# Own-slot values picked by a predicated copy, one spread product per head group, and a new order, in a four-layer kernel

### What is the reference?

```python
logits = x @ router_w + router_b
probs = jax.nn.softmax(logits, axis=-1)
_, top2 = jax.lax.top_k(probs, 2)                 # 2 of E = 4 experts a token
for e in range(e_total):
    member = (top2 == e).any(-1)
    w_tok = jnp.where(member, probs[..., e], 0.0)
    ...                                            # xg, wg: the tokens, those of expert e first
    q = (xg @ wq[e] + bq[e]).reshape(b, s, h, hd)  # k and v likewise; 16 heads of 8
    att = jnp.einsum('bqhd,bkhd->bhqk', q, k) * sm_scale
    att = jnp.where(validg[:, None, None, :], att, -1000000000.0)
    att = jax.nn.softmax(att, axis=-1)
    y = jnp.einsum('bhqk,bkhd->bqhd', att, v).reshape(b, s, d)
    y = y @ wo[e] + bo[e]
    out = out.at[bidx, order].add(wg[..., None] * y)
```

### What does the change do?

The value copy on ScalarE now moves slot 0 alone into `own`, and a new VectorE call, once for each pair of groups, overwrites `own` with slot 1 where the mask of slot 1 is set, reading it from PSUM. The spread matrix has a one for both slots, so that one product per group gives the weight of whichever slot a partition has; it fills one bank in place of two. The multiply then covers 512 columns in place of 1024 and writes what `moe_out` reads; the GpSimd addition is gone. The PSUM bank of the values is released by the new call, not by the ScalarE copy. The lists of calls of all engines are in a new order, with other banks.

```diff
-                ps = take("pv", (b, gp), at, (s["pv_s"], 2 * b + gp + 1))
+                ps = take("pv", (b, gp), at, (s["own_s"], 2 * b + gp + 1))
...
             def moe_spread(b, at):
                 pe.wait_ge(s["rw_s"], b + 1)
-                ps = take_pair(at, (s["a_s"], b + 1))
-                home["e", b] = at
+                ps = take("e", b, at, (s["a_s"], b + 1))
                 for g in range(G):
-                    for slot in range(2):
-                        to = (g % 2) * 2 * P + slot * P
-                        last = mm(ps[:, g // 2, to:to + P], spread_rows[:, 4 * slot + g].rearrange("p h d -> p (h d)"),
-                                  w_rec[:], start=True, stop=True)
+                    last = mm(ps[:, g * P:(g + 1) * P], spread_rows[:, g].rearrange("p h d -> p (h d)"), w_rec[:],
+                              start=True, stop=True)
...
             def moe_out(b, at):
-                pe.wait_ge(s["asum_s"], b + 1)
+                pe.wait_ge(s["a_s"], b + 1)
...
-            def moe_asum(b):
-                pool.wait_ge(s["a_s"], b + 1)
-                if b >= 1:
-                    pool.wait_ge(s["y_ps"], b)
-                pool.tensor_tensor(a_sum[:], a_sb[:, :, 0, :], a_sb[:, :, 1, :], ALU.add).then_inc(s["asum_s"], 1)
...
             # moe_values on ScalarE
-                copy(pv_sb[:, 2 * gp:2 * gp + 2].rearrange("p g t -> p (g t)"), bank[home["pv", (b, gp)]]).then_inc(s["pv_s"], 1)
+                copy(own[:, 2 * gp:2 * gp + 2, :], bank[home["pv", (b, gp)]].rearrange("p (g w t) -> p g w t", g=2, w=2)[:, :, 0, :]
+                     ).then_inc(s["pv_s"], 1)
...
+            def moe_pick(b, gp):
+                dve.wait_ge(s["pv_s"], 2 * b + gp + 1)
+                dve.copy_predicated(own[:, 2 * gp:2 * gp + 2, :], selT[:, b, 1, :].bitcast(U16).unsqueeze(1).to_broadcast([P, 2, P]),
+                                    bank[home["pv", (b, gp)]].rearrange("p (g w t) -> p g w t", g=2, w=2)[:, :, 1, :]
+                                    ).then_inc(s["own_s"], 1)
+
             def moe_attended(b):
                 dve.wait_ge(s["e_ps"], b + 1)
-                dve.wait_ge(s["pv_s"], 2 * b + 2)
-                if b >= 1:
-                    dve.wait_ge(s["asum_s"], b)
-                dve.tensor_tensor(a_sb[:].rearrange("p g w t -> p (g w t)"), pair_row[home["e", b]],
-                                  pv_sb[:].rearrange("p g t -> p (g t)"), ALU.mult).then_inc(s["a_s"], 1)
+                dve.wait_ge(s["own_s"], 2 * b + 2)
+                if b >= 1:
+                    dve.wait_ge(s["y_ps"], b)
+                dve.tensor_tensor(a_sum[:].rearrange("p g t -> p (g t)"), bank[home["e", b]],
+                                  own[:].rearrange("p g t -> p (g t)"), ALU.mult).then_inc(s["a_s"], 1)
```

More of the change, by code:

```diff
@@ L8 @@
 I32 = mybir.dt.int32
+U16 = mybir.dt.uint16
 ALU = mybir.AluOpType
@@ L53, in mixed_layers_kernel @@
         sums, den_rows = sb("sums", [P, G, R]), sb("den_rows", [P, 8, G, 8])
-        spread_rows = sb("spread_rows", [P, 8, H, HD])
+        spread_rows = sb("spread_rows", [P, G, H, HD])
         head_mask, shift_col, bias_col = sb("head_mask", [P, G]), sb("shift_col", [P, G]), sb("bias_col", [P, G])
@@ L102, in mixed_layers_kernel @@
         comb, mv = sb("comb", [P, 2, 2, G, E, HD], BF16), sb("mv", [P, 2, 2, P], BF16)
-        p_sb, pv_sb = sb("p_sb", [P, 4, 2, 2, 2 * P]), sb("pv_sb", [P, G, 2 * P])
+        p_sb, own = sb("p_sb", [P, 4, 2, 2, 2 * P]), sb("own", [P, G, P])
         rec, w_rec = sb("rec", [P, P]), sb("w_rec", [P, P])
-        a_sb, a_sum = sb("a_sb", [P, G, 2, P]), sb("a_sum", [P, G, P])
+        a_sum = sb("a_sum", [P, G, P])
         n3, n3T, qx, qx_bf = sb("n3", [P, D]), sb("n3T", [P, P]), sb("qx", [P, P]), sb("qx_bf", [P, P], BF16)
@@ L133, in mixed_layers_kernel @@
             q_ps q_s qbf_s qslot_s k_ps k_s kbf_s v_ps v_s keys_s mx_ps mx_s comb_s mv_ps mv_s s_ps exp_s
-            pv_ps pv_s den_ps den_s rw_s e_ps a_s asum_s y_ps x2_s x2b_s
+            pv_ps pv_s own_s den_ps den_s rw_s e_ps a_s y_ps x2_s x2b_s
             n3_s n3T_ps n3T_s kvx_ps kvx_s kxh_s qx_ps qx_s qxh_s xm_ps xm_s combx_s cx_ps mvx_s
@@ L526, in _ @@
[L526 to L530, removed]
@@ L566, in _ @@
[L566 to L569, removed]
+            front_nrm(0, 7); front_cT(1, 4); setup_bv(6); front_ft(1, 7); front_rt(0, 6); front_n1T(1, 6)
@@ new lines, in _ @@
+            front_fv(1, 6); front_n2T(0, 7); front_dots(1, 6); front_logits(0, 7); front_nrm(1, 4); moe_q(0, 6)
+            moe_k(0, 7); front_rows(0, 6); front_rt(1, 4); front_sel(0, 6); setup_out_bias(5); front_wrows(0, 6)
+            moe_v(0, 7); moe_max(0, 0, 0, 1); front_cT(2, 6); front_wsel(0, 4); setup_ffn(0, 7); cross_kv(0, 5)
+            moe_max(0, 1, 0, 1); front_ft(2, 6); front_n1T(2, 7); cross_kv(1, 4); front_n2T(1, 6); moe_mv(0, 7)
+            front_fv(2, 4); front_logits(1, 6); moe_q(1, 7); moe_k(1, 6); moe_scores(0, 0, 0, 1); front_rows(1, 6)
@@ new lines, in _ @@
+            front_nrm(2, 7); front_sel(1, 6); moe_scores(0, 1, 0, 1); front_dots(2, 6); moe_q(2, 7)
+            moe_max(1, 0, 0, 2); moe_values(0, 0, 6); moe_sums(0, 7); moe_max(1, 1, 0, 1); moe_k(2, 6)
+            front_sel(2, 7); moe_values(0, 1, 4); front_rt(2, 6); moe_mv(1, 7); front_wrows(1, 5)
+            moe_scores(1, 0, 0, 1); front_wsel(1, 7); moe_spread(0, 6); moe_max(2, 0, 0, 2); moe_q(3, 7)
+            moe_v(1, 6); moe_scores(1, 1, 0, 1); moe_k(3, 7); moe_values(1, 0, 6); moe_max(2, 1, 0, 2)
@@ new lines, in _ @@
+            front_sel(3, 2); moe_sums(1, 3); moe_out(0, 2); moe_mv(2, 7); moe_max(3, 0, 0, 2)
+            moe_scores(2, 0, 1, 3); front_n2T(2, 0); moe_values(1, 1, 1); moe_max(3, 1, 1, 2); moe_q(4, 0)
+            front_logits(2, 6); moe_scores(2, 1, 0, 1); cross_n3T(0, 7); moe_spread(1, 4); moe_k(4, 6); moe_v(2, 4)
+            moe_mv(3, 5); moe_sums(2, 6); front_rows(2, 7); moe_values(2, 0, 4); front_sel(4, 7)
+            moe_scores(3, 0, 0, 1); moe_values(2, 1, 6); cross_q(0, 7); moe_max(4, 0, 0, 2); moe_out(1, 6)
@@ new lines, in _ @@
+            moe_spread(2, 7); cross_max(0, 0, 1); moe_v(3, 6); moe_q(5, 7); moe_scores(3, 1, 0, 2)
+            cross_shifts(0, 6); moe_k(5, 7); moe_max(4, 1, 0, 1); moe_values(3, 0, 6); moe_sums(3, 4)
+            cross_scores(0, 0, 1); moe_mv(4, 6); front_sel(5, 7); moe_v(4, 4); cross_shifted(0, 0); cross_n3T(1, 6)
+            moe_values(3, 1, 7); cross_shifted(0, 1); moe_scores(4, 0, 0, 2); cross_q(1, 6); cross_values(0, 7)
+            moe_max(5, 0, 0, 1); front_wrows(2, 6); cross_kv(2, 7); moe_out(2, 4); front_wsel(2, 6)
@@ new lines, in _ @@
+            cross_max(1, 0, 1); moe_spread(3, 7); moe_q(6, 4); moe_scores(4, 1, 0, 3); cross_scores(1, 1, 2)
+            cross_shifts(1, 0); moe_values(4, 0, 1); moe_sums(4, 6); cross_shifted(1, 0); cross_shifted(1, 1)
+            cross_n3T(2, 7); moe_k(6, 0); moe_max(5, 1, 1, 3); cross_q(2, 1); cross_out(0, 4); front_sel(6, 5)
+            cross_values(1, 0); cross_max(2, 1, 2); moe_mv(5, 6); moe_out(3, 7); moe_values(4, 1, 6)
+            moe_scores(5, 0, 0, 1); moe_v(5, 7); cross_out(1, 4); moe_q(7, 5); cross_shifts(2, 7); moe_spread(4, 6)
@@ new lines, in _ @@
+            moe_max(6, 0, 0, 1); cross_n3T(3, 7); moe_values(5, 0, 4); cross_q(3, 6); tail_n4T(0, 7)
+            front_sel(7, 5); moe_out(4, 0); cross_scores(2, 1, 3); cross_kv(3, 5); moe_v(6, 0); cross_shifted(2, 0)
+            setup_ffn(1, 4); cross_shifted(2, 1); moe_scores(5, 1, 0, 1); cross_values(2, 6); moe_max(6, 1, 0, 2)
+            moe_sums(5, 7); moe_k(7, 6); cross_max(3, 0, 1); moe_values(5, 1, 7); cross_n3T(4, 6); moe_mv(6, 4)
+            cross_out(2, 5); cross_kv(4, 4); cross_q(4, 6); moe_v(7, 5); moe_scores(6, 0, 0, 1); moe_max(7, 0, 2, 3)
@@ new lines, in _ @@
+            moe_spread(5, 0); moe_scores(6, 1, 1, 2); moe_out(5, 0); moe_max(7, 1, 1, 3); setup_ffn(2, 0)
+            moe_sums(6, 4); cross_max(4, 0, 1); moe_mv(7, 6); cross_n3T(5, 7); moe_values(6, 0, 5); tail_gate(0, 3)
+            moe_scores(7, 0, 0, 2); tail_n4T(1, 2); cross_shifts(3, 3); moe_values(6, 1, 6); cross_scores(3, 0, 2)
+            tail_gate(1, 1); cross_q(5, 6); moe_values(7, 0, 7); cross_shifted(3, 0); moe_spread(6, 6)
+            cross_shifted(3, 1); cross_shifts(4, 2); tail_hiddenT(0, 3); tail_n4T(2, 0); cross_values(3, 4)
@@ new lines, in _ @@
+            cross_scores(4, 0, 1); cross_kv(5, 6); cross_out(3, 7); moe_out(6, 4); cross_shifted(4, 0)
+            tail_down(0, 6); cross_shifted(4, 1); cross_max(5, 0, 2); tail_hiddenT(1, 6); tail_gate(2, 1)
+            moe_scores(7, 1, 0, 3); cross_values(4, 4); cross_scores(5, 0, 1); moe_sums(7, 6); cross_out(4, 7)
+            cross_kv(6, 4); moe_values(7, 1, 5); cross_n3T(6, 7); cross_shifts(5, 4); tail_n4T(3, 7); cross_q(6, 4)
+            cross_shifted(5, 0); cross_shifted(5, 1); tail_gate(3, 3); moe_spread(7, 4); cross_values(5, 5)
@@ new lines, in _ @@
```

(111 more changed lines are left out.)

116 lines of the change are left out of this document (removed).

### What does the profiler show before the change?

The page is one execution under the profiler, slowest core; times in us unless marked ns, Lnnn a source line. Parts: engine busy times, 40 slices in busy tenths (PEclk is TensorE's granted clock), DMA queues, the critical chain, the costliest instruction groups (busy, mean ns, idle before and its releaser), DMA issues.

```text
span 277.6 us, 7763 instructions
## 1 busy us (share of the span) xinstructions
PE 228.5 (82%) x2973; PEld 165.4 (60%) x2985; DVE 189.9 (68%) x400; ACT 150.1 (54%) x380; POOL 153.0 (55%) x220
## 2 busy tenths in 40 slices
PE   0658977898989998899899998898998988768353
PEld 0426845667766876756767767565566765544222
DVE  3982846133575375825885869989897699998971
ACT  3842398463576864567548565673735635243110
POOL 8266496478159308197039369475567367454521
PEclk9999999798899999999999999999999999968975
DMA  5402200000000000000000000000000000000000
GB/s 141 134 24 57 64 2 1 2 0 2 2 2 4 0 2 4 2 2 0 2 2 4 5 0 2 4 2 1 2 12 1 2 2 12 9 13 0 9 19 9
DMA packets 7890, 3.90 MB, mean 14 GB/s; under 512 B 2230, under 2 KB 7856, under 8 KB 7856
## 3 DMA queue, kind: packets, MB, share of 16 engines
q1 hardware_dynamic: 6272, 2.63, 3.5%
q10 hardware_dynamic: 1584, 0.79, 1.0%
HBM read 2.89 MB, written 0.52 MB: 12 GB/s over the span
## 4 chain that ended last, share of the span: by engine, by line
PE 53%; DVE 19%; issue 10%; POOL 8%; ACT 7%; POOLq 0%; ACTq 0%; DVEq 0%
PE pair L303 6%; PE pair L366 5%; PE pair L392 5%; PE pair L404 5%; PE pair L380 4%; DVE shift_f L1353 3%; PE pair L458 2%; PE pair L416 2%; ACT p_sb L1002 2%; PE pair L480 2%; PE pair L328 2%; ACT px L1062 2%; POOL ln_rstd L628 2%; DVE pair L1365 2%; PE pair L243 2%
## 5 line engine op out<-in xcount | busy, mean ns | idle before, releaser
L1325 DVE TENSOR_REDUCE comb<-pair 128x8 bf16<-128x1024 f32 x32 | 37.8, 1225 | 25.8 <-PE pair L343 25.7
L1002 ACT ACTIVATE p_sb<-pair 128x1024 f32<-128x1024 f32 x32 | 31.5, 1020 | 10.7 <-PE pair L370 10.7
L710 POOL TENSOR_TENSOR q_bf<-q_sb,selT 128x512 bf16<-128x512 f32 x16 | 18.3, 1155 | 17.1 <-issue 8.6
L719 POOL TENSOR_TENSOR q_slot<-q_sb,selT 128x512 f32<-128x512 f32 x16 | 18.2, 1155 | 11.7 <-ACT selT L833 11.7
L1353 DVE TENSOR_REDUCE shift_f<-pair 128x8 f32<-128x1024 f32 x16 | 18.8, 1218 | 2.1 <-PE pair L444 2.1
L1062 ACT ACTIVATE px<-pair 128x1024 f32<-128x1024 f32 x16 | 16.2, 1023 | 6.8 <-PE pair L469 6.7
L1365 DVE TENSOR_SCALAR pair<-pair 128x1024 f32<-128x1024 f32 x16 | 19.3, 1225 | 0.5 <-PE pair L458 0.5
L366 PE MATMUL pair<-q_slot,k_sb 32*128 32x256 f32 x256 | 18.5, 401 | 1.3 <-issue 0.6
L380 PE MATMUL pair<-p_sb,v_sb 128*32 128x256 f32 x256 | 17.2, 384 | 0.7 <-ACT k_sb L833 0.4
L404 PE MATMUL pair<-w_rec,spread_rows 128*128 128x128 f32 x128 | 16.1, 279 | 0.9 <-ACT p_sb L1002 0.8
L392 PE MATMUL pair<-p_sb,den_rows 128*32 128x128 f32 x512 | 16.4, 283 | 0.0
(11 more groups left out here) (257 smaller groups left out, 611.8 us busy)
## 6 DMA issues: line engine op xcount, KB each, us to landing
out_dram<-result SPq DMA_DIRECT2D x8, 64.0 KB, 1.6
wq_load<-in_L_ffn_wq_dram ACTq DMA_DIRECT2D x1, 256.0 KB, 2.9
wk_load<-in_L_ffn_wk_dram ACTq DMA_DIRECT2D x1, 256.0 KB, 3.4
wv_sb<-in_L_ffn_wv_dram ACTq DMA_DIRECT2D x1, 256.0 KB, 4.1
wo_sb<-in_L_ffn_wo_dram SPq DMA_DIRECT2D x16, 16.0 KB
x_sb<-in_x_dram SPq DMA_DIRECT2D x1, 256.0 KB, 3.8
x_sb<-in_x_dram SPq DMA_DIRECT2D x1, 192.0 KB, 3.0
c_sb<-in_ctx_dram SPq DMA_DIRECT2D x1, 192.0 KB, 3.8
```

Source lines behind the costliest of these rows:

```text
L710: pool.tensor_tensor(q_bf[:, b % 2, slot], q_sb[:, b % 2], selT[:, b, slot, :].unsqueeze(1).to_broadcast([P, G, P]), ALU.mult).then_inc(s[ ...
L1002: act.activation(p_sb[:, 2 * gp + r].rearrange("p k a t -> p (k a t)"), pair_row[home["s", b, gp][r]], ACT.Exp).then_inc(s["exp_s"], 1)
L1325: dve.tensor_reduce(comb[:, b % 2, slot, 2 * r:2 * r + 2, :, 0].rearrange("p i g -> p (i g)"), pair[home["mx", b, slot][r]][:].rearrange(" ...
```

### What were the times without the change?

| | |
|---|---|
| median of 3 runs | 280.01 us (279.73 to 280.26) |
| profiled execution | 279.5 us, span 277.6 us |
| TensorE matmul (PE) busy | 228.5 us, 82% |
| VectorE (DVE) busy | 189.9 us, 68% |
| GpSimd (POOL) busy | 153.0 us, 55% |
| ScalarE (ACT) busy | 150.1 us, 54% |
| chain that ended last | PE 53%, DVE 19%, issue 10%, POOL 8%, ACT 7% |

### Faster or slower?

The kernel now needs 2.4% less time.

The changed kernel takes 273.25 us (median of 4 runs, 272.73 to 273.49) against 279.87 us for the kernel before in the same comparison (4 runs, 279.46 to 280.26): a ratio of 0.976 (95% interval 0.974 to 0.978), 6.6 us less. The profiled execution took 273.37 us.

A forecast was written before the change was run, and what follows sets the result against it. TensorE was taken to set the pace in the expert attention (28.40 of 30 us busy). 280.0 - 8.0 (products) - 1 (GpSimd addition) + 1 (VectorE) = 272.0 us, with leftover waits 272.8 us; range 268.0 to 278.0 us.

The forecast's parts named there:

- The products: Spread products on TensorE, expert attention: halved from 16.1 us, about 8.0 us go, by far most of it on the path.
- The picks and the shorter multiply: VectorE: eight multiplies save 4.2 us, sixteen picks cost 6.7 us; 2.5 us busier, of which perhaps 1 us shows.
- ScalarE's value copies: Value copies of 597 ns on ScalarE shrink by almost half, off the path.
- The GpSimd addition: 1277 ns a batch and an engine hop go; GpSimd isn't the limit, so at most 1 us gained.
- The order: Some of the gain stays as waits of the new order, so 272.8 us in place of the summed 272.0 us.
- The last 38 us: End of the kernel: holds little of what is changed and stays as it was.
- The rival: Pick costs 1.2 us; VectorE, 15 us more work, sets pace from 150 us, holds value banks longer; near 283 us; slower 0.09.

### Why was the prediction right in its total and wrong in two of its terms?

The forecast was 272.8 us (268.0 to 278.0); the changed kernel took 273.25 us. The main cause of the gain is the halved spread products on a TensorE that is busy 28.7 of 30 us in the middle, in an order of calls in which they are on the path: with every product issued twice in the changed kernel and nothing else altered, it took 279.90 us, the time of the kernel before. The order is needed too: all of the changed work in the old order of calls took 279.46 us, and the old work in the new order 292.74 us.

- **The products, forecast as 8.0 us, "by far most" on the path.** Right in kind and about a microsecond too large. Their records fell by 7.2 us (16.1 to 8.9), not to half; in the chain of waits they fell from 13.3 to 6.2 us, and putting them back cost 6.6 to 7.1 us.
- **The picks and the shorter multiply.** The estimates by columns were good: 0.42 us for a pick (439 ns measured) and 0.69 us for the multiply (687 ns). Net they add 2.7 us to VectorE (7.0 us of picks, 4.3 us less of multiplies), near the 2.5 us forecast. VectorE's whole busy time rose by 4.5 us, and this went with the order: it was 189.7 us with the changed work in the old order and 195.4 us with the old work in the new order, against 189.9 us before. ScalarE's value copies fell from 597 to 386 ns, by a third and not "almost half"; no run prices that.
- **The GpSimd addition, "not the limit, at most 1 us".** For the kernel before this fits its trace: TensorE never stood idle before an output product, and the chain of waits passes through it once, for 1.27 us. For the changed kernel it is too low, as the price of this hop depends on the order, for which the forecast had no term. The new order puts the last output product 0.1 us behind the multiply (217.9 and 218.0 us), where it stood 2.3 us behind it (223.0 and 225.2 us). A GpSimd pass of 1.04 us a batch put back between them made the changed kernel 276.70 us, 3.4 us more by the medians (5.0 us by the ratios), and TensorE stood idle before four output products for 3.6 us. For two of these (0.59 and 1.26 us) the pass had started at once; for one (1.51 us) it stood 3.8 us behind other work in GpSimd's list, where I had put it.
- **The order, priced at 0.8 us of leftover waits.** This step failed, and its failure hid behind the right total: the order is worth 6.2 us to the changed work (279.46 against 273.25 us), and 3.3 us when every product is issued twice (283.20 against 279.90 us). Ahead of any changed product the new order was already 3.1 us in front (first weights at 66.5 us and not 69.6 us). The picks now release the bank of the values, and in the old order two values products in a row shared a bank, so that one pick standing late in VectorE's list held TensorE for 4.8 us and the kernel took 284.20 us; with that pick moved up it took 279.46 us. There the products were worth 3.7 us and not 6.6 us.
- **The last 38 us "stay".** From the last cross-attention sum to the last result it was 22.3 us before and is 23.9 us after; the kernel with doubled products has 24.0 us there, so it is the order's and not the products'. The down product of the feed-forward layer took 382 ns a record and not 324 ns, with TensorE's clock lower.
- **The rival, picks of 1.2 us and 283 us.** It did not happen: no pick took over 0.46 us. The other half of its mechanism, value banks held longer, is real, as the 284.20 us show.

Two kernels in between lead in three steps from the kernel before to the changed one; the sizes are by the ratios. The picks and all else of the change but the products and the order cost 3.9 us (old order, every product issued twice: 283.20 us). The new order then gives 3.5 us back (279.90 us). The halved products give 7.1 us (273.25 us). The forecast had no cost, a loss of 0.8 us and a gain of 8.0 us for these. (The first two steps are known only to within about 2.5 us, by the intervals of the ratios.) So the total was met partly by luck: a cost that it did not have and a gain that it did not have cancelled. Taken in another sequence the steps have other sizes, as the order and the products each are worth more with the other, and the old-order kernels hold my placing of the picks.

The Trainium skill says in "Perfetto Trace Analysis", section "Identifying the Most-Contended Engine", that matmul busy share is not a good measure of how close a kernel is to its roofline. The traces here agree as far as they go: TensorE's busy time fell by 1.8 us while the kernel gained 6.6 us, and in the old order the same busy time (226.3 us) went with 279.46 us.

### What carries over to other kernels?

Where all engines run fixed lists, work taken away pays only if the lists are laid out anew for it; test a change and its order apart (each alone, and the removed work doubled back), as either alone may be worth nothing or less. When an operation takes over the release of a PSUM bank, its place in its engine's list becomes TensorE's wait: put it first behind its input, or give the next product another bank. A hop over an engine is priced by how closely its consumer stands behind it and by what stands ahead of it in that engine's list, not by the engine's busy share; and an order laid out without the hop makes it dearer.

### What did the runs show of the hardware that was not expected?

The predicated copy of 256 float32 columns from PSUM under a 16-bit mask, broadcast over two groups, takes 430 to 451 ns. By the multiplies of 512 and 1024 columns (687 and 1221 ns: 1.04 ns a column and 0.15 us) a plain operation of 256 columns would take an estimated 420 ns, so the predicate costs next to nothing.

The faster kernel ran TensorE at a lower mean clock, 0.932 against 0.954 of full. Stretches at its two levels, from the windows view of the changed kernel (columns as above):

```profile
50.00:53.00 3.00, 2.03 (x23) 1.70 (x26) 2.50 (x9) 1.21 (x4) 1.01 (x1) 1.00 0.02 5
53.00:57.00 4.00, 3.86 (x54) 3.26 (x50) 1.02 (x9) 3.36 (x6) 0.72 (x1) 1.00 0.00 0
57.00:58.00 1.00, 1.00 (x19) 0.59 (x12) 0.00 (x0) 0.00 (x0) 0.92 (x2) 0.50 0.00 0
58.00:64.00 6.00, 6.00 (x52) 4.54 (x49) 0.47 (x1) 3.13 (x4) 5.76 (x6) 0.52 0.00 0
64.00:69.00 5.00, 5.00 (x123) 3.88 (x116) 4.73 (x7) 1.18 (x3) 0.00 (x0) 1.00 0.01 3
228.00:235.00 7.00, 6.77 (x81) 5.37 (x81) 3.99 (x9) 1.49 (x3) 1.62 (x4) 0.54 0.01 2
```

If all time below full is at half (1.2 and not 2.4 GHz), the means give 36.9 us at half in the changed kernel (2 x 0.068 x 271.6) and 25.5 us before (2 x 0.046 x 277.6). It fell to half at 57 us. TensorE's records fill 3.86 of the 4 us before (2.03 of the 3 us before those); among them are 16 records of products with a single column, at 54.0 to 55.9 us. The Trainium skill, "TensorE: Matmul & The Clock Gate", section "What's actually happening", has two states of the clock gate and the slow one as the default that activity releases. The two levels agree with the slices (0.50 and 1.00 in nearly all of 2 us); what made it fall there was not tried, and no run prices what the lower clock cost.
